# Probabilities times v in three f32r passes, in layer 1's epilogue units

## What was changed

In the epilogue units probabilities times v becomes three f32r passes on high and low parts, as in the units ahead of them. ScalarE's evictions of the transposed probabilities and of v write f32r high parts in place of f32 copies; VectorE gets four low parts of the probabilities and two of v per unit; TensorE calls `probs_v_split` in place of `probs_v`. The orders of the steps within these units change on TensorE, VectorE, ScalarE and GpSimd. Unit 24 becomes an ordinary unit, and unit 30 gets lists of its own on ScalarE and VectorE, since unit 31 still reads v as f32.

```diff
@@ -490,16 +490,16 @@
             def unit_1_epilogue(U, n, b, ln):

                 V = U + 1
+                split_high(U)
                 ln_power(ln + 0)
                 rms_power(V, 0)
-                split_high(U)
                 residual_x1(b)
                 rms_power(V, 1)
                 ln_power(ln + 1)
                 rms_power(V, 2)
                 start_y(b)
+                rms_power(V, 3)
                 ln_power(ln + 2)
-                rms_power(V, 3)
                 split_low(U)
                 xT_low(n, b)

@@ -851,30 +851,6 @@
                 o_high(U, 1, 0)
                 high_v(U, 0, V)
                 high_v(U, 1, V)
-
-            def unit_1_handover(U):
...

             def unit_1_prologue(U, n, b):

@@ -906,21 +882,46 @@
                 V = U + 1
                 copy_qkT(U, 0)
                 copy_qkT(U, 1)
+                copy_qkT(U, 2)
+                square_sums(V, 0)
+                copy_qkT(U, 3)
+                exp_head(U, 0, 0)
+                exp_head(U, 1, 0)
+                high_probsT(U, 0)
+                square_sums(V, 1)
+                exp_head(U, 2, 0)
+                square_sums(V, 2)
+                high_probsT(U, 1)
+                exp_head(U, 3, 0)
+                high_probsT(U, 2)
+                o_high(U, 0, 0)
+                square_sums(V, 3)
+                high_probsT(U, 3)
+                o_high(U, 1, 0)
+                high_v(U, 0, V)
+                high_v(U, 1, V)
+                xT_out(n, b, 0)
+
+            def unit_1_epilogue_last(U, n, b):
+
+                V = U + 1
+                copy_qkT(U, 0)
+                copy_qkT(U, 1)
                 square_sums(V, 0)
                 copy_qkT(U, 2)
                 copy_qkT(U, 3)
                 exp_head(U, 0, 0)
                 square_sums(V, 1)
                 exp_head(U, 1, 0)
-                copy_probsT(U, 0, 0)
+                high_probsT(U, 0)
                 exp_head(U, 2, 0)
-                copy_probsT(U, 1, 0)
+                high_probsT(U, 1)
                 exp_head(U, 3, 0)
                 o_high(U, 0, 0)
                 square_sums(V, 2)
-                copy_probsT(U, 2, 0)
+                high_probsT(U, 2)
                 square_sums(V, 3)
-                copy_probsT(U, 3, 0)
+                high_probsT(U, 3)
                 o_high(U, 1, 0)
                 xT_out(n, b, 0)
                 copy_v(U, 0, V)
@@ -1060,11 +1061,11 @@
             unit_1_prologue(0, PRE, PRE)
             with act.Fori(1, NB - PRE) as U:
                 unit_1_prologue(U, U + PRE, U + PRE)
-            with act.Fori(NB - PRE, LAG - 1) as U:
+            with act.Fori(NB - PRE, LAG) as U:
                 unit_1(U)
-            unit_1_handover(LAG - 1)
-            with act.Fori(LAG, UL - 1) as U:
+            with act.Fori(LAG, UL - 2) as U:
                 unit_1_epilogue(U, U - LAG + NB, U - LAG)
+            unit_1_epilogue_last(UL - 2, 2 * NB - 3, NB - 3)
             unit_1_last(UL - 1, 2 * NB - 2, NB - 2)
             unit_2_first(UL, 2 * NB - 1, NB - 1)
             with act.Fori(UL + 1, UL + LAG) as U:
@@ -1588,6 +1562,44 @@

                 V = U + 1
                 epilogue_1_stats(b, 0)
+                low_qkT(U, 0)
+                low_qkT(U, 1)
+                epilogue_1_mean(b, 0)
+                low_qkT(U, 2)
+                row_max(U, 0, 0)
+                row_max(U, 1, 0)
+                low_qkT(U, 3)
+                normalise(U, 0, 0)
+                scale_qk(V, 0)
+                row_max(U, 2, 0)
+                epilogue_1_out(b, 0)
+                low_probsT(U, 0)
+                row_max(U, 3, 0)
+                normalise(U, 1, 0)
+                epilogue_1_stats(b, 1)
+                normalise(U, 2, 0)
+                epilogue_1_mean(b, 1)
+                low_probsT(U, 1)
+                scale_qk(V, 1)
+                epilogue_1_out(b, 1)
+                o_low(U, 0, 0)
+                scale_qk(V, 2)
+                normalise(U, 3, 0)
+                epilogue_1_stats(b, 2)
+                epilogue_1_mean(b, 2)
+                low_probsT(U, 2)
+                low_probsT(U, 3)
+                scale_qk(V, 3)
+                epilogue_1_out(b, 2)
+                o_low(U, 1, 0)
+                low_v(V, 0)
+                low_v(V, 1)
+                add_y(U)
+
+            def unit_1_epilogue_last(U, b):
+
+                V = U + 1
+                epilogue_1_stats(b, 0)
                 epilogue_1_mean(b, 0)
                 low_qkT(U, 0)
                 low_qkT(U, 1)
@@ -1831,11 +1847,11 @@
                 unit_1_prologue(U, U + PRE)
             with dve.Fori(NB - PRE, NB) as U:
                 unit_1(U, True)
-            with dve.Fori(NB, LAG - 1) as U:
+            with dve.Fori(NB, LAG) as U:
                 unit_1(U)
-            unit_1_handover(LAG - 1)
-            with dve.Fori(LAG, UL - 1) as U:
+            with dve.Fori(LAG, UL - 2) as U:
                 unit_1_epilogue(U, U - LAG)
+            unit_1_epilogue_last(UL - 2, NB - 3)
             dve.wait_ge(tables_copied, 1)
             unit_1_last(UL - 1, NB - 2)
             unit_2_first(UL, NB - 1)
@@ -2161,27 +2177,27 @@
                 transpose_qk(U, 2)
                 scores(U, 0, 0, (xT_copied, xT_count))
                 transpose_qk(U, 3)
+                scores(U, 1, 0)
                 project(V, 1, 0, w_v)
-                scores(U, 1, 0)
                 scores(U, 2, 0)
-                project(V, 2, 0, w_v)
                 transpose_probs(U, 0, 0)
                 scores(U, 3, 0)
+                project(V, 2, 0, w_v)
                 transpose_probs(U, 1, 0)
-                probs_v(U, 0, 0)
-                probs_v(U, 1, 0)
+                probs_v_split(U, 0)
+                transpose_probs(U, 2, 0)
+                probs_v_split(U, 1)
                 project(V, 3, 0, w_v)
-                transpose_probs(U, 2, 0)
+                out_project(U, 0, w_u)
+                out_project(U, 1, w_u)
                 transpose_probs(U, 3, 0)
-                out_project(U, 0, w_u)
-                probs_v(U, 2, 0)
-                out_project(U, 1, w_u)
-                probs_v(U, 3, 0)
                 project(V, 4, 0, w_v)
+                probs_v_split(U, 2)
+                probs_v_split(U, 3)
+                project(V, 5, 0, w_v)
                 transpose_x(n, U)
                 out_project(U, 2, w_u)
                 out_project(U, 3, w_u)
-                project(V, 5, 0, w_v)

             def unit_1_last(U, n):
```

## What the kernel has to compute

```python
x = x + layernorm(attn(layernorm(x)))        # layer 1
x = x + layernorm(ffn(layernorm(x)))         # layer 2: rotary causal attention, then a gated sum of experts

# layer 1, attn:
q, k, v = x @ wq, x @ wk, x @ wv
scores = rms_norm(q) @ rms_norm(k).T
probs = softmax(scores)
out = (probs @ v) @ wo                       # summed over the heads
```

## Baseline

| | before |
|---|---|
| median of 3 runs | 1400.88 us |
| profiled execution, its own time | 1402.32 us |
| its span | 1400.3 us |
| TensorE (PE) busy | 1372.7 us, 98% |
| VectorE (DVE) busy | 1153.1 us, 82% |
| ScalarE (ACT) busy | 949.6 us, 68% |
| GpSimd (POOL) busy | 414.1 us, 30% |
| chain that ended last: PE, DVE, ACT | 90%, 4%, 2% |
| granted TensorE clock | 0.997 |

### One profiled run, no edit

The page is one execution under the profiler, slowest core; times in us unless marked ns, Lnnn a source line. Parts: engine busy times, 40 slices in busy tenths (PEclk is TensorE's granted clock), DMA queues, the critical chain, the costliest instruction groups (busy, mean ns, idle before and its releaser), DMA issues.

```text
span 1400.3 us, 33558 instructions
## 1 busy us (share of the span) xinstructions
PE 1372.7 (98%) x9299; PEld 1244.6 (89%) x9299; DVE 1153.1 (82%) x3151; ACT 949.6 (68%) x3348; POOL 414.1 (30%) x510
## 2 busy tenths in 40 slices
PE   8999999999999999999989999999999999999997
PEld 7888888888888888888879999999999999898896
DVE  7787777777777777877888888888888888888788
ACT  6777776776776776777756666666666666666774
POOL 4334333333333333565531111111111111111654
PEclk9999999999999999999999999999999999999999
DMA  4212112111112112222244444444444444442012
GB/s 151 85 63 70 53 62 72 52 62 73 52 62 73 52 62 81 79 82 79 83 129 136 134 126 130 130 133 135 132 131 135 135 128 132 120 113 70 26 37 69
DMA packets 77593, 130.58 MB, mean 93 GB/s; under 512 B 10960, under 2 KB 17392, under 8 KB 77552
## 3 DMA queue, kind: packets, MB, share of 16 engines
q1 hardware_dynamic: 77408, 130.00, 30.3%
q10 hardware_dynamic: 144, 0.07, 0.0%
HBM read 26.22 MB, written 4.19 MB: 22 GB/s over the span
## 4 chain that ended last, share of the span: by engine, by line
PE 90%; DVE 4%; ACT 2%; issue 2%; DMA 1%; POOL 0%; SPq 0%; ACTq 0%; DVEq 0%
PE ps_proj L1900 23%; PE ps_proj L1867 13%; PE ps_y L2005 12%; PE ps_tr L1963 7%; PE ps_s L1949 6%; PE ps_s L1945 6%; PE ps_o L1992 5%; PE ps_o L1976 4%; PE ps_tr L1917 4%; PE ps_proj L2047 3%; PE ps_o L1978 2%; PE ps_o L2073 1%; PE ps_tr L2073 1%; PE ps_s L2019 1%; DVE qkT_low L1124 1%
## 5 line engine op out<-in xcount | busy, mean ns | idle before, releaser
L1192 DVE TENSOR_SCALAR probs<-probs,inv_sum 128x256 f32<-128x256 f32 (+1 forms) x512 | 171.0, 376 | 9.1
L712 ACT ACTIVATE probs<-probs,neg_max 128x128 f32<-128x128 f32 (+1 forms) x256 | 114.0, 452 | 94.8 <-DVE neg_max L1181 94.7
L425 POOL CAST w_high<-w_stage (+1 forms) x64 | 39.9, 624 | 430.8 <-DMA w_stage<-in_weights 430.8
L1867 PE MATMUL ps_proj<-xq_high,w_high 128*128 128x256 f32 x512 | 156.8, 306 | 0.0
L2005 PE MATMUL ps_y<-w_high,oT_high 128*128 128x256 f32 (+1 forms) x512 | 149.9, 293 | 1.4 <-DVE oT_low L1204 0.4
L703 ACT ACTIVATE scratch<-ps_proj 128x128 f32<-128x128 f32 x504 | 132.3, 285 | 26.5 <-PE ps_proj L1900 26.5
L1867 PE MATMUL ps_proj<-xq_low,w_high 128*128 128x256 f32 x512 | 144.8, 283 | 0.0
L1867 PE MATMUL ps_proj<-xq_high,w_low 128*128 128x256 f32 x512 | 144.6, 282 | 0.0
L2005 PE MATMUL ps_y<-w_high,oT_low 128*128 128x256 f32 (+1 forms) x512 | 144.2, 282 | 0.0
L2005 PE MATMUL ps_y<-w_low,oT_high 128*128 128x256 f32 (+1 forms) x512 | 144.2, 282 | 0.0
L457 POOL TENSOR_TENSOR rstd_qk<-meansq,minus_half 128x4 f32<-128x4 f32 x128 | 134.1, 1048 | 10.0
(11 more groups left out here) (235 smaller groups left out, 4545.9 us busy)
## 6 DMA issues: line engine op xcount, KB each, us to landing
w_stage<-in_weights SPq DMA_DIRECT2D x64, 256.0 KB, 2.6
scratch<-rot_a SPq DMA_DIRECT2D x128, 128.0 KB, 2.3
base_sum<-rot_b SPq DMA_DIRECT2D x128, 128.0 KB, 2.3
xq_high<-xT_high SPq DMA_DIRECT2D x63, 256.0 KB, 2.3
xq_low<-xT_low SPq DMA_DIRECT2D x63, 256.0 KB, 2.4
xv_high<-xT_high SPq DMA_DIRECT2D x63, 256.0 KB, 2.3
xv_low<-xT_low SPq DMA_DIRECT2D x63, 256.0 KB, 2.4
res<-in_x SPq DMA_DIRECT2D x14, 256.0 KB, 2.8
```

Source lines behind the costliest of these rows:

```text
L712: last = act.activation(probs[:, h, t, 0:n], src, ACT.Exp, scale=1.0 if layer == 0 else -1.0, bias=neg_max[:, h, t:t + 1], accum_out=row_s ...
L1192: last = dve.tensor_scalar(probs[:, h, t, 0:n], probs[:, h, t, 0:n], inv_sum[:, h, t:t + 1], None, ALU.mult)
L1867: last = pe.matmul(ps_proj[i % 2][:, hh * T:(hh + 1) * T], w_part[w][:, lo:lo + D], xq_part[a][:, c], start=(hh == 0 and n == 0), stop=(n ...
```

## Forecast, written ahead of the run

The prediction took TensorE as the bound before, and afterwards a VectorE without slack in a loop with TensorE: units of 22.9 us, 0.7 us more over five and somewhat less for the sixth, plus 4 us, 1405.0 us, range 1398.5 to 1410.0.

## On the chip

Change in run time: +1.5%.

The changed kernel takes 1421.74 us (median of four runs, 1420.33 to 1424.24) against 1400.8 us of the kernel before beside it: a ratio of 1.0148, with a 95% interval of 1.0136 to 1.016. It is 20.9 us slower.

The account below looks back on a forecast made before the run.

Parts of the forecast that it names:

- five units at 0.7 us more each: Epilogue units, five full ones: each takes 22.9 us, 0.7 us more than before.
- VectorE's added work: Epilogue units: four low parts of probabilities and two of v at 0.684 us each add 4.1 us a unit.
- The sixth unit: Last of the six epilogue units, unit 30: loses somewhat less than the 0.7 us of the five full units.
- The f32r passes: TensorE, probabilities times v: six f32r passes take 0.71 us a head, against 0.86 us for two f32 matmuls.
- The gain of 0.6 us a unit: TensorE in the epilogue units: 0.15 us saved a head gives 0.6 us a unit, 3.6 us over six.
- VectorE without slack: Epilogue units: VectorE's 17.75 and 4.1 us give 21.85 us, just over the 21.6 us TensorE would need.
- The loop: From y over sixteen VectorE steps, 10.5 us, and TensorE's 11.6 us back: not below 22.4 us with handovers, taken as 22.9.
- The other side of the forecast: VectorE's added work falls into its gaps, units keep TensorE's 21.6 us, kernel ends at 1397.5 us; faster 0.15.

## Looking back

### Why the prediction was right in its side and wrong in its size

The forecast was 1405.0 us with a range of 1398.5 to 1410.0: slower, by 4 us, since VectorE would have no slack with the added low parts. Measured were 1421.74 us, slower by 20.9 us. Two terms of its sum failed: five units at 0.7 us more each lost 2.15 us each, and the sixth, taken at less than 0.7 us, lost 10.3 us. The side was right partly by luck, since VectorE's added work, the reason given for it, is not what set the length.

**The main cause.** The new orders of the four engines' lists cost most of the time, not the split of the product. With these orders, one misfit of unit 30 mended (next point) and the product still in f32 without any low part, the kernel took 1414.06 us, 11.9 us more than the kernel before beside it; with the split added it took 1414.07 us. By the traces, from the end of unit 24 (its addition to y) to the end of unit 32, the kernel before takes 181.3 us, the orders alone 191.4, the split with them 193.5, and the changed kernel 200.4: orders 10.1 us, split 2.1 us (which the medians do not resolve), misfit of unit 30 6.9 us. One caution: without the low parts, the normalisation of head 1, for which TensorE waits, falls beside an addition on GpSimd and takes 1.17 us instead of 0.62. Without that overlap the orders alone might cost some 0.5 us less in each of the five units and the split as much more (an estimate from these two durations); no run shows it.

**The sixth unit, the largest error.** The prediction took five units at 0.7 us more and "somewhat less for the sixth", unit 30. That unit lost 10.3 us, 22.17 to 32.49 us. It shares TensorE's new list, in which the last projection of v and head 3's product come before the output projection, but it has a VectorE list of its own that keeps nearly the old order: head 3's low part behind the layer norm's output, the last scaling behind the low part of the head pair's product. TensorE waited 2.15 and 2.01 us there, and after the first of these waits its granted clock fell to 0.50, so that the projection took 2.7 us instead of 1.4. With only these two steps moved ahead of the layer norm's output the kernel took 1414.07 us, 7.7 us less. The prediction did not set this unit's VectorE list beside TensorE's new one.

**The f32r passes.** The step that six passes take 0.71 us a head against 0.86 us was right (597.22 to 597.93). The gain of 0.6 us a unit did not show in the length: with the new orders TensorE waits 0.9 us in each unit for the normalisation of head 1, with the split and without it.

**VectorE's added work.** The prediction took 4.1 us a unit; VectorE's busy time rose by 3.7 us, from 17.75 to 21.41 us. But the conclusion that VectorE without slack sets the length was wrong. With the low parts narrowed to 64 of 512 columns in the five units, VectorE was busy 19.71 us and idle 4.1 us in each, and their length fell by 0.5 us only, from 24.3 to 23.8 us.

**The loop.** The prediction followed a loop from y over sixteen VectorE steps to the normalisation of the second head (head 1), and then over TensorE's work back to y: 10.5 and 11.6 us, not below 22.4, taken as 22.9. The loop fits the traces and was mis-sized. From y to the transposes of that head it is 11.2 us (577.93 to 589.12), from there to y 13.1 us (to 602.25), together 24.3. Before, the same parts were 10.6 and 11.5 us (598.90, 609.54, 621.05), and TensorE did not wait at those transposes. With the orders alone they are 11.2 and 13.0 us (578.21, 589.37, 602.38), so the second part is long without the split too. That part, TensorE's 11.6 us, was the larger miss: it now holds all three late projections, of which one, of 1.39 us, stood behind y before, and the prediction does not mention this move. For further waits it allowed 0.5 us.

**The other side of the forecast**, that VectorE's work falls into its gaps, fits the split taken within the new orders by the medians (1414.06 against 1414.07 us, with the caution above), but the orders had to be paid for. The old orders were no way out as tried: with the split in them, and the low parts at one set of places in VectorE's list, the kernel took 1437.36 us. TensorE then waited for low parts 16 times, 16.6 us in all, in some four units.

**What stays open.** No single step of the new orders could be named. Two tries to undo one wait or one move alone made the kernel slower: the normalisations of heads 1 and 2 ahead of the layer norm's statistics 1433.64 us, the last projection put back behind y 1421.5 us. In both, the step moved alone opened a wait elsewhere: with the normalisations first, VectorE waited 1.52 us for GpSimd, whose work now came later; with the projection put back, the next weights came later, and GpSimd, which needs them first in its new list, waited 4.75 us for them. So the second try does not show that the projection's move, the largest change in the loop's second part, is harmless.

### What to carry to other kernels

When several in-order engines are tied by semaphores, a reorder is a cost of its own: measure the new orders without the new work, and the new work without the new orders, before either is blamed. When one engine's list changes, read every special last or first unit that shares it against the other engines' lists; one stale order in one unit of 64 cost a third of the loss here. Busy time taken from an engine with waits in its list can give little back: here 1.7 us less of VectorE's busy time in a unit gave 0.5 us. A step put back alone is no clean test when another list was changed to go with it.

### What was not expected of the hardware

VectorE's normalisation of the probabilities (a tensor_scalar from SBUF to SBUF) takes 0.62 us for two halves, and 1.17 us (new orders without the split) or 1.64 us (normalisations moved first) when GpSimd's addition of two SBUF tensors runs: in the latter run 590.99 to 592.63 beside GpSimd's 591.06 to 592.48. Row maxima and low parts, which read PSUM, keep their 0.68 us beside the same addition (changed kernel, GpSimd from 587.32 to 588.60, low part at 587.07, row maximum at 587.67). The Trainium skill, page SBUF — State Buffer, section Who interferes with whom, says that a tensor_scalar can take the port pair that VectorE shares with GpSimd, and that whoever comes second is blocked for the whole of the other's instruction; the rows agree, as the pair of normalisations ends just after GpSimd's addition. So work that moves a step on VectorE by half a microsecond can double it. With the narrow low parts, the normalisation of head 1 began 0.47 us sooner after y (10.05 instead of 10.52 us) and took 1.04 us beside GpSimd's addition, and TensorE's transposes behind it began only 0.05 us sooner.

In unit 30 of the changed kernel TensorE worked at a granted clock of 1.00 (2.4 GHz), waited 2.15 us, and began the next six passes; within these the granted clock fell to 0.50 (1.2 GHz), ahead of the second wait of 2.01 us. The projection's six passes then took 2.7 us instead of 1.4. Waits of up to 1.0 us, in the other units and in unit 30 with the two steps moved, left the granted clock at 1.00.
